# Splitting x on GpSimd in pieces of 128 columns, and moving a square root of ScalarE between two output scalings

## What was changed

On GpSimd a group's split is made in four pieces of 128 columns, each first high, then low, instead of one pass of 512 columns for each; the semaphores count pieces, and TensorE waits for all four of a group as before. On ScalarE the root of the first norm of groups 3 and 4 (`sqrt1`) moves from behind the first square of a stage to the stage before, between its second and its third output scaling.

```diff
--- before.py
+++ after.py
@@ -361,11 +361,13 @@
             def split_x(g):
 
                 pool.wait_ge(ld_xr[min(g - 1, 2)], 16)
-                g_.tensor_scalar(xT[:, g - 1, :], xr[:, g - 1, :], 1.0, None, ALU.mult).then_inc(x_hi, 1)
-                pool.wait_ge(x_hi, g - 1)
-                g_.tensor_tensor(xT[64:P, g - 1, :], xr[64:P, g - 1, :], xT[64:P, g - 1, :].bitcast(F32), ALU.subtract
-                                 ).then_inc(x_split, 1)
-                pool.wait_ge(x_split, g - 1)
+                for c in range(TPG):
+                    cols, n = slice(P * c, P * (c + 1)), TPG * (g - 2) + c + 1
+                    g_.tensor_scalar(xT[:, g - 1, cols], xr[:, g - 1, cols], 1.0, None, ALU.mult).then_inc(x_hi, 1)
+                    pool.wait_ge(x_hi, n)
+                    g_.tensor_tensor(xT[64:P, g - 1, cols], xr[64:P, g - 1, cols], xT[64:P, g - 1, cols].bitcast(F32), ALU.subtract
+                                     ).then_inc(x_split, 1)
+                    pool.wait_ge(x_split, n)
 
             split_x(2)
             pool.wait_ge(ld_k, 16)
@@ -512,10 +514,11 @@
                     sqrt2(g)
                     copy_pe(TPG + 2)
                     copy_pe(TPG + 3)
-                    scale_out(g, range(tiles(g)))
+                    scale_out(g, range(2))
+                    sqrt1(e + 1)
+                    scale_out(g, range(2, tiles(g)))
                 elif s < G - 1:
                     square(g, 0)
-                    sqrt1(e)
                     square(g, 1)
                     copy_gather(s, s)
                     square(g, 2)
@@ -525,7 +528,10 @@
                     copy_selT(s)
                     hidden2(s)
                     bias_y3(s)
-                    scale_out(g, range(tiles(g)))
+                    scale_out(g, range(2))
+                    if e < G:
+                        sqrt1(e + 1)
+                    scale_out(g, range(2, tiles(g)))
                 elif s == G - 1:
                     square(g, 0)
                     square(g, 1)
@@ -1038,7 +1044,7 @@
                         pe_.wait_ge(first_split, 1)
                         pe_.wait_ge(r_split, 2)
                     else:
-                        pe_.wait_ge(x_split, g - 1)
+                        pe_.wait_ge(x_split, TPG * (g - 1))
                         pe_.wait_ge(state_scaled, TPG * (g - 1))
                 pe_.wait_ge(pe_copied, tile0(g) + c + 1)
                 t.matmul(u_tile(c), ident, pe_u[:, tile0(g) + c, :], start=True, stop=False)
```

## The computation

```python
h = einsum('bsf,fd->bsd', x, W) + pe            # embedding, d = 512
h = concatenate([cls_tok, h], axis=1)           # 1,025 tokens
# state-space layer, states n = 128
u  = einsum('btd,nd->btn', layernorm(h), B) * inv_decay_t
h  = h + einsum('btn,dn->btd', cumsum(u, axis=1) * decay_t, C)
# adder on nibbles, for the tokens that carry a mark
n  = layernorm(h)
h  = h + where(active, n + 2 * one_hot(result) ..., n)   # 3-layer pipelines of width 160
```

## Baseline

| | |
|---|---|
| time, median of 3 runs | 98.38 us (98.1 to 98.98) |
| the profiled execution: its own time / the span of its slowest core | 99.11 us / 97.2 us |
| spans of the eight cores | 90.1 to 97.2 us |
| busy: TensorE / VectorE / ScalarE / GpSimd | 80% / 62% / 45% / 26% |
| chain that ended last: TensorE / VectorE / DMA / ScalarE | 45% / 17% / 13% / 4% |
| the output scalings (L449), 17 of them | 12.4 us |
| the splits on GpSimd: L364, 3 of 512 columns | 4.5 us, 1,491 ns each |
| the Newton product L674 on VectorE at 41.09 us (128x5) and at 51.74 us (128x4) | 0.16 us each |
| the roots of the first norm (L431), 4 of them | 188 to 206 ns each |

### One profiled run, no edit

How to read it: one execution, slowest core, us unless ns; L and a number is a source line. 1 busy time by engine, 2 the same in 40 slices (tenths; PEclk the granted TensorE clock), 3 DMA queues, 4 the chain that set the end, 5 groups by cost and what they waited for, 6 DMA issues and landing times.

```text
span 97.2 us, 1557 instructions; the slowest of 8 cores (90.1 to 97.2 us)
## 1 busy us (share of the span) xinstructions
PE 77.6 (80%) x458; PEld 59.4 (61%) x458; DVE 60.6 (62%) x290; ACT 43.6 (45%) x107; POOL 25.4 (26%) x54
## 2 busy tenths in 40 slices
PE   5999059912999993999999999998989969896200
PEld 5899059902997632974777666884558647783100
DVE  0796814789006899899998879989953855000400
ACT  5124921100131363569693495934995196402000
POOL 5160000056007390056943143031700500000000
PEclk9999966997558999999999999999999999855555
DMA  2999899999998200000000001900065004980020
GB/s 40 261 154 149 168 270 315 323 290 209 301 383 193 65 0 0 0 0 0 0 7 0 3 3 58 375 0 3 0 238 195 5 3 179 342 288 0 3 66 9
DMA packets 8321, 11.90 MB, mean 122 GB/s; under 512 B 2994, under 2 KB 4274, under 8 KB 8308
## 3 DMA queue, kind: packets, MB, share of 16 engines
q1 hardware_dynamic: 8308, 11.76, 42.1%
HBM read 7.56 MB, written 4.20 MB: 121 GB/s over the span
## 4 chain that ended last, share of the span: by engine, by line
PE 45%; DVE 17%; DMA 13%; SPq 10%; issue 9%; ACT 4%; DVEq 1%; ACTq 0%
DMA peT<-in_peT 13%; PE bank L1062 9%; PE bank L1030 5%; PE bank L1119 4%; DVE h L727 4%; PE bank L1072 4%; PE bank L1061 3%; SPq L307 3%; PE bank L1044 3%; PE bank L1108 2%; DVE state_in L697 2%; PE bank L1122 2%; ACT o_sb L441 2%; DVE rs L674 2%; PE bank L1117 2%
## 5 line engine op out<-in xcount | busy, mean ns | idle before, releaser
L1062 PE MATMUL bank<-wc_sb,stateT 128*128 128x512 f32 x32 | 16.3, 592 | 0.0
L1030 PE MATMUL bank<-BW,peT 128*128 128x160 f32 x64 | 12.9, 368 | 4.1 <-DMA peT<-in_peT 4.1
L441 ACT ACTIVATE o_sb<-h,h_sum 128x512 f32<-128x512 f32 x17 | 12.2, 717 | 5.1 <-DVE h L727 4.9
L1030 PEld LDWEIGHTS bank<-BW,peT 128*128 128x128 f32 x64 | 11.9, 244 | 4.1 <-issue 4.1
L449 ACT ACTIVATE o_sb<-h,out_bias,out_scale 128x512 f32<-128x512 f32 x17 | 12.4, 805 | 0.8 <-POOL out_bias L386 0.8
L727 DVE SCALAR_TENSOR_TENSOR h<-bank,pe_sb 128x512 f32<-128x512 f32 x16 | 11.0, 686 | 1.4 <-PE bank L1062 1.3
L1044 PE MATMUL bank<-pe_u,k_sb 128*128 128x160 f32 x32 | 7.7, 345 | 3.5 <-DMA k_sb<-in_consts 3.4
L1061 PE MATMUL bank<-w_x,xT 128*128 128x512 f32 x16 | 9.3, 578 | 0.0
L1044 PEld LDWEIGHTS bank<-pe_u,k_sb 128*128 128x128 f32 x32 | 5.8, 218 | 5.0 <-DMA k_sb<-in_consts 3.7
L364 POOL TENSOR_SCALAR xT<-xr 128x512 fp32r<-128x512 f32 x3 | 4.5, 1491 | 15.5 <-DMA xr<-in_x_rep 15.5
L404 POOL TENSOR_SCALAR sel<-k_sb,slot_of 128x80 fp32r<-128x80 f32 x13 | 6.2, 497 | 6.9 <-DVE slot_of L805 6.9
(11 more groups left out here) (153 smaller groups left out, 164.9 us busy)
## 6 DMA issues: line engine op xcount, KB each, us to landing
out<-o_sb SPq DMA_DIRECT2D x3, 1024.0 KB
peT<-in_peT SPq DMA_DIRECT2D x4, 512.0 KB, 11.2
pe_sb<-in_pe SPq DMA_DIRECT2D x4, 512.0 KB, 14.1
out<-o_sb SPq DMA_DIRECT2D x1, 640.0 KB
xr<-in_x_rep SPq DMA_DIRECT2D x2, 256.0 KB, 9.1
wc_sb<-in_wc SPq DMA_DIRECT2D x1, 512.0 KB, 9.7
xr<-in_x_rep SPq DMA_DIRECT2D x1, 512.0 KB, 15.9
ffn_sb<-in_ffn SPq DMA_DIRECT2D x1, 400.5 KB, 13.0
```

The costliest lines, as they stand in the source:

```text
L441: a.activation(o_sb[:, i, :], h1[:, i, :], ACT.Square, bias=h_sum[:, i:i + 1], scale=-float(D), accum_out=h_sq[:, i:i + 1]).then_inc(h_squ ...
L1030: ins = t.matmul(ps_pe(k), peT[:, k, c, :], BW2[:, c, :], start=(c == 0), stop=(c == DC - 1))
L1062: t.matmul(ps_h[i % 2][:, :], stateT[:, g % 2, c * P:(c + 1) * P], CT, start=False, stop=True).then_inc(h_ready, 1)
```

## A guess before measuring

Between 44 and 56 us the chain lies almost wholly on TensorE, whose first layer waits for ScalarE's feature copy. Terms: +2.3 - 0.7 = +1.6 us, giving 100.0 us, range 98.7 to 101.3.

## Measured

Change in run time: +9.0%.

The changed kernel takes 106.66 us (median of 4 runs, 106.06 to 107.08), the kernel before 98.68 us (98.1 to 104.96) beside it. The medians are 8 us apart, and the ratio of 1.090, with an interval of 1.077 to 1.104, says slower.

A forecast was written before the change was run, and what follows sets the result against it.

The forecast's parts named there:

- The step that failed: Stage 0's three late output scalings on ScalarE: feature copy comes 2.3 us later, so TensorE waits; counted as +2.3 us.
- The gain of the pieces: GpSimd's split: a VectorE product held 1.20 us should be held about a quarter as long; gain 0.7 of 1.04 us.
- The later root: Next stage on ScalarE: same sum gives 59.3 against 58.0 us, less 0.2 and 1.13 idle, so it costs nothing.
- the earlier root helped nobody: VectorE reached its reciprocal after the root was done, so having the root earlier brings nothing.
- The strongest way to the other side: The 2.3 us are absorbed behind TensorE's stage while VectorE's whole block goes: 97.4 us; faster by over 1% had chance 0.09.

## Looking back

### Why the prediction was wrong

The forecast was 100.0 us, slower by 1.6; it was 106.66. The direction and the wait behind it were right, and the size was missed by a factor of five.

**Main cause.** The root of group 3, put between the second and the third output scaling of stage 0, makes ScalarE wait 2.93 us for a variance that VectorE delivers later; three scalings stand behind the root, so ScalarE copies the adder's features 2.0 us later, TensorE stands idle 1.97 us, and its granted clock then falls from 1.0 to 0.5 for nearly 7 us, which costs about 3 us more. No core was spared. With this one root moved and nothing else the kernel took 107.84 us; with all of the change but this root, 100.64 us; the kernel before took 99.97 us beside both.

**The step that failed.** The prediction said that the copy comes 2.3 us later "and TensorE waits", and took the wait for the whole price. The wait was sized well (2.0 us). What was left out, and so put at nothing, is what TensorE did after this wait: it ran on at half speed although it was busy again. When 13 added products filled most of the wait, five of eight cores kept the clock and had lost about 2 us by the second pass, the three that did not keep it 5.0. Where TensorE did not wait at this place (32 profiled cores with this root at its old place), none lost the clock in stages 1 and 2; with the wait of 2.0 us all 16 did. The kernel before shows the price already, in its last stage, where the clock is 0.5 and four products of the second layer (L1119) take 1.07 us of the chain (at 85.73 us) where they take 0.60 in the first pass; the prediction has no term for it. The Trainium skill, "TensorE: Matmul & The Clock Gate", Part 1, says that the array's clock is gated by how busy TensorE has recently been, with a half-rate and a full-rate state; the trace agrees, with 1.0 before the wait and 0.5 after it.

**The gain of the pieces** was put at 0.7 us, because a VectorE product of 0.16 us was held for 1.20 us until GpSimd's subtraction of 512 columns ended. It was smaller: with the pieces alone the stretch from VectorE's first state to the first output scaling became 0.3 us shorter on the middle core and 0.6 on the worst. The 1.20 us row came from the one core whose page was shown; in the same split on three others such an operation was held for 1.15, 1.00 and 0.83 us until the subtraction ended, and on four none fell into it. This split waits for a load of x, and it began between 31.8 and 35.1 us on the eight cores. With the pieces the same product was held for 0.41 us and another operation for 0.42 us on one core, so a part of the gain was given back, as the prediction allowed for. The Trainium skill, "SBUF — State Buffer", section "SBUF: two separate sides", says that VectorE's operations with two inputs from this memory and GpSimd's operations that read it exclude each other for a whole instruction. The trace agrees for the subtraction (VectorE's product ended at 36.55 us, GpSimd's subtraction at 36.53), and not for the rounding pass before it: a product of VectorE of the kernel before started at 47.20 us, within a rounding pass of 46.93 to 48.43 us, and took 0.36 us, and on the eight cores no such operation of VectorE was held to the end of a rounding pass of 1.49 us; they took 0.15 to 0.59.

**The later root**, said to cost nothing, cost nothing: with it moved and the first one back, the copy of the second pass came 18.5 us after the first output scaling on all eight cores, as in the kernel before. And the earlier root helped nobody, as was said: no stage became shorter.

**The strongest way to the other side**, that the wait would be absorbed behind TensorE, did not come about: its idle time before the first layer went from nothing to 1.97 us.

**What stays open.** The time is that of the slowest core. Over five executions of the changed kernel the middle one of the eight cores took 100.2 us and the slowest 105.0 (medians); over 14 of the kernel before, timed beside the other runs, 95.1 and 97.7. So the middle core lost 5.1 us, which the cause above explains, and the slowest 7.3. In the profiled execution the slowest three had lost the clock a second time, in stage 3, and ended 3 to 5 us behind the others (counted from the first output scaling). This second loss also occurs without the first root (on two of eight cores with the pieces alone, three with the later root moved too) and in neither of two profiled executions of the kernel before. On all 13 cores that lost the clock in stage 3, TensorE had waited 0.36 us at the first layer of the third pass a few microseconds before. But all 56 profiled cores of all the kernels have this wait, the kernel before too, and 43 kept the clock; and by the mean clocks of untraced executions the kernel before loses it about as often as the kernel with the pieces. So the second loss is not shown to be the change's own. What decides on which core it comes, and whether the main loss makes it more frequent, was not found; so the cause of the 2.2 us that the slowest core lost beyond the middle one stays open.

### What to carry to other kernels

Before an instruction that waits is moved ahead in an engine's list, compare the time at which the engine gets there with the time at which its operand is ready: whatever stands behind it inherits the difference. A new wait of TensorE can cost twice, by its length and by a half-speed stretch after it; here 2.0 us of waiting cost 5.0. And where the time is that of the slowest of eight cores, a row of one core is looked up on the others before it goes into a sum.

### What the runs showed of the hardware that was not expected

A single idle stretch of 2.0 us between busy ones was followed by half speed on all eight cores of the changed kernel and on all eight of the kernel with the first root alone. An idle stretch of 0.4 us at the same place was followed by it on three cores of eight with the same program, and one of 0.36 us at the third pass on 13 of 56. So the outcome of a short gap is not decided by the program alone; the Trainium skill, "TensorE: Matmul & The Clock Gate", Part 1, says that the chip's watch on TensorE's activity runs freely and does not start anew with a kernel; that would fit, and no run here shows it.

On GpSimd a quarter of the columns cost more than a quarter of the time: the rounding took 532 ns for 128 columns and 1,491 ns for 512, the subtraction 454 ns and 1,267 ns.
